# Scan stage: other slots for the down products, moments and turns of x, and the second residual on GpSimd

### Which function is being tuned?

```python
x = x + _L0_xattn_ref(_layernorm(x), fside, ctx_1024)          # front stage
x = x + _L0_ffn_ref(_layernorm(x), lut, gate_idx, up_idx, down_idx)   # 1376 inner columns
x = x + _L1_xattn_ref(ctx_1024, _layernorm(x), ...)            # scan over 512 steps, 16 states
x = x + _L1_ffn_ref(_layernorm(x), ...)                        # 32 experts, top 8

def step(state, inp):                     # in the third layer
    d, b, c, u = inp
    state = state * jnp.exp(d[..., None] * A) + (d * u)[..., None] * b[:, None, :]
    return state, jnp.einsum('bdn,bn->bd', state, c)
# y = (ys + D * u) * silu(z), with z the normalised x
# the second layer: down(silu(gate(x)) * up(x))
```

### What was edited?

- DOWNS_AT: in batch 0 one down in each of slots 5 to 13, and the rest in slots 14 to 17 (4, 4, 3, 2); in batches 1 and 2 none in slot 3 and one in slot 17; batch 3 starts at slot 5 and ends with five in slot 15.
- CHUNKS_AT and TURN_SLOT: in batch 3 normalising and turning x and all chunks of layer two lie one slot or so later.
- The first moments of the next batch, and their aggregate, all lie in slot 14 instead of 14 and 15; GpSimd's scale for them follows at the end of slot 15 instead of the start of slot 0.
- z: the transposes of slot 6 come ahead of the downs, and the last two ahead of the sums of states. Normalising for z is put one step later within slot 3, its last tile in slot 4.
- The second residual: four additions of 128x512 go from VectorE in slot 7 to GpSimd, behind its product of inputs.
- In slots 1 to 3 TensorE does 16 more transposes of a constant each.

```diff
+DOWNS_AT = ({5: 1, 6: 1, 7: 1, 8: 1, 9: 1, 10: 1, 11: 1, 12: 1, 13: 1, 14: 4, 15: 4, 16: 3, 17: 2},
+            {4: 1, 5: 1, 6: 2, 7: 2, 8: 2, 9: 1, 10: 1, 11: 1, 12: 1, 13: 1, 14: 3, 15: 3, 16: 2, 17: 1},
+            {4: 1, 5: 1, 6: 2, 7: 2, 8: 2, 9: 1, 10: 1, 11: 1, 12: 1, 13: 1, 14: 3, 15: 3, 16: 2, 17: 1},
+            {5: 1, 6: 2, 7: 2, 8: 2, 9: 2, 10: 1, 11: 2, 12: 1, 13: 2, 14: 2, 15: 5})
+TURN_SLOT = (1, 1, 1, 2)
...
+            def second_residual(b):                       # GpSimd
+                for t in range(TT):
+                    pool.wait_ge(yz_ready, TT * b + t + 1)
+                    last = nc.gpsimd.tensor_tensor(x2[:, t, :], x2[:, t, :], y[:, (b + 1) % 2, t, :], ALU.add)
+                last.then_inc(x3_ready, 1)
...
-                if l == (0 if b > 0 else 1):
-                    scale_and_shift(0, b)
+                if g == 1:
+                    scale_and_shift(0, 0)
+                if g < ALL - 1:
+                    inputs_product(g + 1)
+                if l == UNITS - 1 and b + 1 < NB:
+                    scale_and_shift(0, b + 1)
                 if l == 3 and b > 0:
                     scale_and_shift(1, b - 1)
-                if g < ALL - 1:
-                    inputs_product(g + 1)
+                if l == Z_SLOT + 1 and b > 0:
+                    second_residual(b - 1)
...
+            def stay_busy_early(n):                       # TensorE
+                for _ in range(n):
+                    nc.tensor.transpose(Dp[:, 3, 0:P], ident[:, :], ident[:, :])
...
+                if l == Z_SLOT and 0 < b < NB:
+                    z_transposes(b - 1, 0)
+                    z_transposes(b - 1, 1)
                 for i in downs[:before]:
                     down(i)
                 if l == Z_SLOT and 0 < b < NB:
-                    z_transposes(b - 1, 0)
-                    z_transposes(b - 1, 1)
+                    z_transposes(b - 1, 2)
+                    z_transposes(b - 1, 3)
...
+                if g in (1, 2, 3):
+                    stay_busy_early(16)
...
                 if g < ALL:
                     sum_states(g, 0)
-                if l == Z_SLOT and 0 < b < NB:
-                    z_transposes(b - 1, 2)
                 for i in downs[before:]:
                     down(i)
-                if l == Z_SLOT and 0 < b < NB:
-                    z_transposes(b - 1, 3)
...
-                    if l == 3 and b > 0:                  # ScalarE
-                        normalise(1, b - 1, x2, t)
+                    if l == 3 and b > 0 and t > 0:
+                        normalise(1, b - 1, x2, t - 1)
+                    if l == 4 and b > 0 and t == 0:
+                        normalise(1, b - 1, x2, 3)
...
-            def second_residual(b, t):                    # VectorE
-                if t == 0:
-                    dve.wait_ge(yz_ready, TT * b + TT)
-                last = nc.vector.tensor_tensor(x2[:, t, :], x2[:, t, :], y[:, (b + 1) % 2, t, :], ALU.add)
-                if t == TT - 1:
-                    last.then_inc(x3_ready, 1)
...
-                    moments(0, xt[:, (b + 1) % 2, :, :], (0,))
-                if l == UNITS - 1 and b + 1 < NB:
-                    moments(0, xt[:, (b + 1) % 2, :, :], (2,))
+                    moments(0, xt[:, (b + 1) % 2, :, :], (0, 1))
```

More of the change, by code:

```diff
@@ L920 @@
 HALVES = 2 * CH
-CHUNKS_AT = ((3, 4, 5, 6, 7, 8, 9, 10, 11, 12, 13),) + (NB - 1) * ((2, 3, 4, 5, 7, 8, 9, 10, 11, 12, 13),)
-DOWNS_AT = ({4: 1, 5: 1, 6: 1, 7: 2, 8: 1, 9: 2, 10: 1, 11: 2, 12: 1, 13: 1, 14: 3, 15: 3, 16: 3},
[3 rows of a table removed]
+CHUNKS_AT = ((3, 4, 5, 6, 7, 8, 9, 10, 11, 12, 13), (2, 3, 4, 5, 7, 8, 9, 10, 11, 12, 13),
+             (2, 3, 4, 5, 7, 8, 9, 10, 11, 12, 13), (3, 4, 5, 7, 8, 9, 10, 11, 12, 13, 14))
+DOWNS_AT = ({5: 1, 6: 1, 7: 1, 8: 1, 9: 1, 10: 1, 11: 1, 12: 1, 13: 1, 14: 4, 15: 4, 16: 3, 17: 2},
[3 rows of a table added]
+TURN_SLOT = (1, 1, 1, 2)
 Z_SLOT = 6
@@ L964 @@
 ON_CHIP = EARLY * TT - 2 * STAGED
-SENDS_AT = ({8: 3, 9: 3, 10: 3, 11: 3, 12: 3, 13: 3, 14: 3, 15: 3}, {9: 2, 10: 3, 11: 3, 12: 3, 13: 3, 14: 3, 15: 3, 16: 4})
+SENDS_AT = ({8: 4, 9: 3, 10: 3, 11: 3, 12: 3, 13: 3, 14: 3, 15: 2}, {9: 2, 10: 3, 11: 3, 12: 3, 13: 3, 14: 3, 15: 3, 16: 4})
 FIRST_BYTE = 16512
@@ L1883, in last_z_transposes @@
                 last.then_inc(zT_ready, 1)
-            for g in range(ALL + 1):
+            for g in range(ALL + 2):
                 b, l = divmod(g, UNITS)
@@ L1906, in _ @@
                     logits(chosen, 3)
-                if l == 1 and 0 < b < NB:
+                if 0 < b < NB and l == TURN_SLOT[b]:
                     rows_transposes(b, 2)
@@ L1928, in _ @@
                     logits(b - 1, 2)
-                if l == 0 and 0 < b < NB:
+                if 0 < b < NB and l == TURN_SLOT[b] - 1:
                     rows_transposes(b, 0)
                     rows_transposes(b, 1)
-                if l == 1 and 0 < b < NB:
+                if 0 < b < NB and l == TURN_SLOT[b]:
                     rows_transposes(b, 3)
@@ L2256, in aside @@
                         rows_to_columns(b - 2, 3)
-                    if l == (0 if b > 0 else 1):
+                    if l == (TURN_SLOT[b] - 1 if b > 0 else 1):
                         normalise(0, b, xt[:, b % 2, :, :], t)
-                    if l == 1 and b > 0 and t < 2:
+                    if b > 0 and l == TURN_SLOT[b] and t < 2:
                         rows_high(b, t)
-                    if l == 2 and (t < 2 if b > 0 else t > 1):
-                        rows_high(b, 2 + t if b > 0 else t - 2)
+                    if b > 0 and l == TURN_SLOT[b] + 1 and t < 2:
+                        rows_high(b, 2 + t)
+                    if g == 2 and t > 1:
+                        rows_high(0, t - 2)
                     if g == 3 and 0 < t < 3:
                         rows_high(0, 1 + t)
-                    if l == 3 and b > 0:
-                        normalise(1, b - 1, x2, t)
+                    if l == 3 and b > 0 and t > 0:
+                        normalise(1, b - 1, x2, t - 1)
+                    if l == 4 and b > 0 and t == 0:
+                        normalise(1, b - 1, x2, 3)
                     if l == 4 and b > 0:
@@ L2598, in _ @@
                     dve.wait_ge(x_in[(b + 1) % 2], 16 * ((b + 1) // 2) + 16 * ((b + 1) % 2))
-                    moments(0, xt[:, (b + 1) % 2, :, :], (0,))
-                if l == UNITS - 1 and b + 1 < NB:
-                    moments(0, xt[:, (b + 1) % 2, :, :], (2,))
-                if l == 1 and b > 0:
+                    moments(0, xt[:, (b + 1) % 2, :, :], (0, 1))
+                if b > 0 and l == TURN_SLOT[b]:
                     rows_low(b, 0)
-                if l == 2 and b > 0:
+                if b > 0 and l == TURN_SLOT[b] + 1:
                     rows_low(b, 2)
@@ L2613, in _ @@
                 if l == UNITS - 2 and b + 1 < NB:
-                    moments(0, xt[:, (b + 1) % 2, :, :], (1,))
-                if l == UNITS - 1 and b + 1 < NB:
-                    moments(0, xt[:, (b + 1) % 2, :, :], (3,))
+                    moments(0, xt[:, (b + 1) % 2, :, :], (2, 3))
                 if l == 0 and b >= EARLY:
                     shift(b - 2)
-                if l == 1 and b > 0:
+                if b > 0 and l == TURN_SLOT[b]:
                     rows_low(b, 1)
+                if b > 0 and l == TURN_SLOT[b] + 1:
+                    rows_low(b, 3)
                 if l == 2 and b > 0:
-                    rows_low(b, 3)
                     residual(b - 1, 0)
@@ L2637, in _ @@
                     row_weights(b - 2)
-                if g == 0 or l == UNITS - 1 and b + 1 < NB:
+                if g == 0 or l == UNITS - 2 and b + 1 < NB:
                     aggregate(0)
@@ L2649, in _ @@
                     gated(b - 1, 1)
-                if l == Z_SLOT + 1 and b > 0:
-                    second_residual(b - 1, 0)
-                    second_residual(b - 1, 1)
                 products(g, 0)
@@ L2670, in _ @@
                     gated(b - 1, 3)
-                if l == Z_SLOT + 1 and b > 0:
-                    second_residual(b - 1, 2)
-                    second_residual(b - 1, 3)
                 products(g, 1)
```

### Where does the old version spend its time?

How to read it: one execution, slowest core, us unless ns; L and a number is a source line. 1 busy time by engine, 2 the same in 40 slices (tenths; PEclk the granted TensorE clock), 3 DMA queues, 4 the chain that set the end, 5 groups by cost and what they waited for, 6 DMA issues and landing times. The chain is left out here.

```text
span 1850.3 us, 23512 instructions
## 1 busy us (share of the span) xinstructions
PE 1559.5 (84%) x8194; PEld 1213.0 (66%) x8194; DVE 1273.9 (69%) x1725; ACT 875.9 (47%) x1445; POOL 812.7 (44%) x507
## 2 busy tenths in 40 slices
PE   5857768678629997997899589979999999999896
PEld 3444445445417765675666467748888999989785
DVE  6677588686758889898889779844555555555452
ACT  3443545546333344244434333435656666665563
POOL 1010011010054455454568456766615676762555
PEclk9878888888758998998999889978999999999998
DMA  7988899986863472465359435659989999999876
GB/s 206 346 272 272 280 305 369 331 280 202 309 220 114 148 284 98 139 220 217 122 186 334 183 99 205 238 209 325 367 279 244 254 257 261 260 247 237 213 169 84
DMA packets 181256, 434.14 MB, mean 235 GB/s; under 512 B 43392, under 2 KB 45440, under 8 KB 165264
## 3 DMA queue, kind: packets, MB, share of 16 engines
q1 hardware_dynamic: 106608, 269.34, 43.9%
q0 software_dynamic: 33520, 77.37, 18.2%
q10 hardware_dynamic: 41008, 85.89, 13.0%
HBM read 235.43 MB, written 205.48 MB: 238 GB/s over the span
## 5 line engine op out<-in xcount | busy, mean ns | idle before, releaser
L1549 POOL TENSOR_TENSOR mix_st<-mix_Bb,mix_du 128x2048 f32<-128x2048 f32 x64 | 292.0, 4562 | 247.9 <-DVE mix_st L2428 239.2
L2420 DVE TENSOR_TENSOR_SCAN mix_st<-mix_YY,mix_st 128x512 f32<-128x512 f32 x256 | 311.9, 1218 | 56.5 <-ACT mix_YY L2095 40.2
L2095 ACT ACTIVATE mix_YY<-mix_dt,mix_A 128x512 f32<-128x512 f32 x256 | 176.9, 691 | 318.4 <-DVE mix_st L2420 318.1
L1628 POOL DMA_INDIRECT out_x<-moe_ys,moe_meta x130 | 210.6, 1620 | 201.3 <-ACT moe_ys L2238 107.3
L1766 PE MATMUL mix_G<-mix_xThi,mix_wup 128*128 128x512 f32 x704 | 248.4, 424 | 9.5 <-issue 9.5
L1994 PE MATMUL mix_Dp<-moe_xhi,moe_whi 128*128 128x288 f32 x768 | 234.4, 305 | 2.5 <-ACT moe_xhi L2201 1.5
L1994 PE MATMUL mix_Dp<-moe_xlo,moe_whi 128*128 128x288 f32 x768 | 228.4, 297 | 0.0
L1994 PE MATMUL mix_Dp<-moe_xhi,moe_wlo 128*128 128x288 f32 x768 | 228.4, 297 | 0.0
L469 PE MATMUL front_L<-front_oh,front_pick 128*128 128x512 f32 x528 | 177.5, 474 | 45.0 <-ACT front_wst L617 28.6
L1793 PE MATMUL mix_YY<-mix_ident,mix_st 128*128 128x128 f32 x1024 | 138.8, 288 | 78.3 <-DVE mix_st L2428 78.3
L2567 DVE TENSOR_TENSOR moe_xlo<-mix_G,moe_xhi 128x512 fp32r<-128x512 f32 (+1 forms) x160 | 101.9, 638 | 139.6 <-ACT moe_xhi L2201 136.8
(11 more groups left out here) (257 smaller groups left out, 2828.7 us busy)
## 6 DMA issues: line engine op xcount, KB each, us to landing
x_by_expert<-front_zeros ACTq DMA_DIRECT2D x16, 4480.0 KB, 24.6
mix_wup<-w_halves SPq DMA_DIRECT2D x44, 1024.0 KB, 4.9
moe_raw<-in_ew SPq DMA_DIRECT2D x32, 1280.0 KB, 8.1
moe_xt<-x_by_expert SPq DMA_DIRECT2D x128, 256.0 KB, 7.6
front_idx<-in_idx SPq DMA_DIRECT2D x44, 384.0 KB, 9.4
mix_Bb<-bc_rows SPq DMA_DIRECT2D x16, 1024.0 KB, 8.9
mix_Cb<-bc_rows SPq DMA_DIRECT2D x16, 1024.0 KB, 9.9
w_halves<-front_wst SPq DMA_DIRECT2D x44, 256.0 KB, 8.3
```

Source lines behind the costliest of these rows:

```text
L1549: nc.gpsimd.tensor_tensor(st[:, g % STBUF, :, :], Bb[:, q, :, :], du[:, k % 2, :].unsqueeze(1).to_broadcast([P, NG, S]), ALU.mult).then_in ...
L1628: pool.indirect_dma_start(out=out_rows, out_offset=bass.IndirectOffsetOnAxis(ap=meta[0:rows, e % MBUF, j, 0:1].bitcast(U32), axis=0), in_= ...
L2095: nc.scalar.activation(dA, dt[:, k % 2, :], ACT.Exp, scale=A[:, c, m:m + 1]).then_inc(da_ready, 1)
L2420: nc.vector.tensor_tensor_scan(r, dA, r, 0.0, ALU.mult, ALU.add).then_inc(scanned, 1)
```

### What were the times without the change?

| | |
|---|---|
| time, median of 3 runs | 1845.23 us (1844.9 to 1851.89) |
| profiled execution | 1852.06 us, span 1850.3 us |
| first product of the scan stage starts | 521.3 us |
| TensorE (PE) busy | 1559.5 us, 84% |
| VectorE (DVE) busy | 1273.9 us, 69% |
| ScalarE (ACT) busy | 875.9 us, 47% |
| GpSimd (POOL) busy | 812.7 us, 44% |

### What was predicted before the run?

In the scan stage VectorE and TensorE were taken to set the limit in turns. The terms 7 + 2.5 + 5 + 5 + 2 - 3.5 = 18 us off gave 1827 us, with a range of 1814 to 1843 us.

### What happened to the run time?

Faster: a run takes 0.7% less time than it did.

The kernel took 1835.95 us (median of 5 runs, 1833.18 to 1836.45) against 1845.88 us before (5 runs, 1844.9 to 1851.89). The ratio is 0.993, with a 95% interval of 0.9904 to 0.9956: faster, by about 13 us by the ratio and 10 by the medians.

A forecast was written before the change was run, and what follows sets the result against it.

The forecast's parts named there:

- Half of 16.3 us goes, and full TensorE slots take back part; I keep 5 us.: VectorE's waits for transposes of z, 16.3 us: half should go, TensorE's following slots are nearly full, 5 us gain kept.
- Of 10.2 us that normalising waits for GpSimd's scale, I keep 5.: Slots that turn x and z: ScalarE's normalising waits 10.2 us for GpSimd's scale; 5 us counted as gain.
- The second residual saves 7.6 us of VectorE, of which 5.5 may be lost to collisions; 2 stay.: Three batches: 7.6 us leave VectorE, up to 5.5 us back where products meet GpSimd's additions; 2 us gain.
- Batch 0: 7 us from single downs, 2.5 from the first chunk, 3.5 back in the late slots.: Three 11.20 us slots fall to about 8.8; first chunk loses its down; four more downs in slots 14 to 17 cost 3.5.
- The strongest way to the other side: Late downs delay turning x in slot 17, additions slow VectorE's products: about 25 us back, 1852 us; slower: 0.09.

### Why was the prediction right in the time and wrong in its parts?

The time was forecast as 1827 us within 1814 to 1843, from 18 us of gain. 1835.95 us lies inside, and the kernel is faster by 0.7%. But two large terms of the sum were wrong, in opposite directions: turning z earlier gave 17.5 us where 5 were counted, and the scale for z cost 8.6 where a gain of 5 was counted. So the time came out inside the range in part by luck.

**The main cause.** The gain comes from turning z earlier in slot 6. The four turns of a batch now stand ahead of the sums of states, so VectorE's gating no longer waits, and slot 6 falls from 15.56, 17.32 and 17.15 us to 10.86, 10.85 and 10.86. With this order put into the kernel before and nothing else, slot 6 lost 17.4 us in all, and the kernel took 1826.63 us against 1850.5 (ratio 0.9887). The whole change came to 0.993, since its other parts gave back more than they earned: 17.5 us from slot 6, but 13.4 from all 64 slots.

**"Half of 16.3 us goes, and full TensorE slots take back part; I keep 5 us."** This is the step that failed most. All of the wait went. In the kernel before, TensorE was busy 10.69 of 10.80 us in slot 7 of batch 1, and that was read as a reason why the gain of slot 6 would be taken back. But slot 7 only starts earlier: with the order of z alone it stayed at 10.87 us and slot 8 at 11.23. The time to be had lay in slot 6, where TensorE idled for 3.7 us. The Trainium skill, in the opening note of "Perfetto Trace Analysis", says that busy time of matmuls is a bad measure of how near a kernel is to its roofline, as they are pipelined. This case's traces agree: in the changed kernel, where VectorE's additions had left slot 7, the same work of TensorE in it filled 10.49 of 10.50 us, so the busy time followed the length of the slot.

**"Of 10.2 us that normalising waits for GpSimd's scale, I keep 5."** The wait grew to 13.6 us, and slot 3 got 8.6 us longer in three batches. The diff puts GpSimd's product of inputs ahead of the scale for z, so the scale starts 5.7 us later in the slot (0.95 us ahead of the slot's first scan before, 4.77 behind it after), normalising holds ScalarE for 4.71 us, the decays queue behind it, and a scan waits 4.30 us. The prediction counted half of all these waits as a gain and did not reckon with the second scale's place behind the product. With the scale alone put back ahead of the product, slot 3 fell from 12.79, 13.85 and 13.82 us to 9.78, 10.54 and 10.50, and the kernel took 1826.85 us (ratio 0.9864).

**"The second residual saves 7.6 us of VectorE, of which 5.5 may be lost to collisions; 2 stay."** The mechanism was right, the size and with it the sign were wrong: by the slots that it reaches the move cost 3.0 us. The two products of slot 7 took 2.00 and 2.25 us against 1.22 while GpSimd added, and slot 7 got 0.37 us shorter. GpSimd came out of it late: slot 8 got 0.49 us longer, and in batch 2, where GpSimd also sends rows, its product of slot 10 met one of VectorE's, which took 5.19 us instead of 1.22. With the additions put back on VectorE, slots 7 and 8 went to 10.87 and 11.23 us and slot 10 to 10.31, and the kernel took 1834.96 us, the same within its interval.

**"Batch 0: 7 us from single downs, 2.5 from the first chunk, 3.5 back in the late slots."** Nearly right. Slots 4 to 13 gave 8.2 us; slot 8 went from 11.20 to 8.68 and slot 4, which has the first chunk, only from 12.08 to 10.68 (10.66 to 11.33 in the other three runs that have this part). The runs do not part the down that left slot 4 from its granted clock, which rose from 0.93 to 1.00. Slots 14 and 15 took 3.7 back, but not for the reason given. TensorE was not full, busy 11.10 of 14.10 us in slot 14; VectorE waited 2.52 us for a buffer that the tenth down frees, when nine lay in slots 5 to 13, and the moments packed there added to it.

**What the sum left out.** Batch 3 turns its x a slot later, and the diff also moves one of GpSimd's sends of rows from slot 15 of batch 2 to its slot 8. Slots 0 to 2 of batch 3 lost 7.0 us; ScalarE had waited 5.58 us there for rows still being sent, and that wait is gone. Which of the two moves did it was not tried. With neither of them, in the run with the order of z alone, the wait was 4.07 us and these slots 2.3 us shorter than before. Slots 9 to 15 of batch 3, where its chunks and downs now lie later, got 4.0 us longer. All moments packed into slot 14 cost 1.45 us in each of batches 1 and 2, and slot 15 gave nothing back; spread again, the scan stage was 3.2 us shorter (1831.56 us, ratio 0.9895).

The strongest way to the other side, late downs that hold up the turning of x in slot 17, did not come: slot 1 of batches 1 and 2 took 10.01 and 11.72 us, against 10.64 and 12.83 before. Against the run with the order of z alone, where these slots took 8.95 and 11.76, at most 1.1 us of it is there, in batch 1.

What stays open is TensorE's clock. Slot 15 of batch 2 took 11.94 us in two of the runs (the additions put back, and the order of z alone) and 10.27 and 10.26 before and after: in those two the granted clock fell to 0.50, the lower level of 1.2 GHz, and the slot's first down took 2.95 and 3.56 us instead of 1.88. TensorE had stood idle for 3.12 and 2.12 us just before; but in the kernel before it had idled 2.14 us at the same place and kept 1.00. In slot 1 of batch 1 it was the kernel before that lost 1.7 us in this way, with a down of 3.14 us. Why the clock fell in one execution and not in another, the runs do not show.

### What carries over to other kernels?

Where engines with fixed orders hand work to each other, price a change by the wait it removes in its own slot. A neighbouring slot that looks full need not take the gain back; here it kept its length and just started earlier. And read each moved line of a diff for what it now stands behind: a scale of 128x4 elements behind a product of 4.56 us cost 8.6 us in three batches, more than any other part but the turning of z earned.

### What did the runs show of the hardware?

VectorE's product, with both operands in SBUF, stood still until an instruction of GpSimd that had started before it ended. In slot 10 of batch 2 after the change, GpSimd's product started first and ran its full time; VectorE's started 0.49 us later and ended 1.09 us after GpSimd's, close to its own length of 1.22. GpSimd's timeline first, then VectorE's:

```profile
953.36 4.59 POOL L1551 TENSOR_TENSOR mix_st<-mix_Bb,mix_du 128x2048 f32<-128x2048 f32 x1
```

```profile
952.71 1.22 DVE L2441 TENSOR_TENSOR_SCAN mix_st<-mix_YY,mix_st 128x512 f32<-128x512 f32 x1 [0.18 <-ACT mix_YY L2112]
953.85 5.19 DVE L2449 TENSOR_TENSOR mix_st<-mix_st,mix_Cb 128x1024 f32<-128x1024 f32 x1
```

The scans, which read one operand from PSUM, kept their 1.22 us beside the same product (the scan at 709.30 us in slot 3 ran under GpSimd's of 707.58 to 712.14). GpSimd pays too: its four additions took 6.99 us in slot 7, in which the two products of VectorE fell, or 1.75 each; one of its products of the same size took 1.27 us before the change, when it met none of them. The Trainium skill, in "SBUF — State Buffer", section "SBUF: two separate sides", says that an instruction of VectorE with two SBUF inputs and one of GpSimd that reads SBUF share a pair of ports as an exclusive lock, held for the whole instruction; the 5.19 us agree. So the price of such a meeting is not a factor but about what is left of the other engine's instruction: 4.10 us in slot 10, and 1.22 us where, with the scale put back ahead, a product of VectorE took 2.30 us. It depends on the phase in which the two engines meet.
